# An attention and expert layer in float32: fewer warming products, a later table load, a wider key rotation and shared copies of the row maxima

### What does this kernel compute?

```python
# x: (2, 1024, 128); the same normalised xn feeds both branches
xn = layernorm(x)                                   # no scale, no shift
# first branch: 16 heads of 8
q, k, v = xn @ wq.T + bq, xn @ wk.T + bk, xn @ wv.T + bv
q = q * cos + rotate_half(q) * sin                  # over the 8 of each head
k = k * cos + rotate_half(k) * sin
first = softmax(q @ k.T / sqrt(8)) @ v @ wo.T + bo
# second branch: 8 heads of 128, 8 experts each, the best 2 chosen by sigmoid gates
q2, k2 = einsum(xn, q_w), einsum(xn, k_w)
v2 = sum_e gate_v[..., e] * (xn @ v_w[h, e])
ctx = softmax(q2 @ k2.T / sqrt(128)) @ v2
second = sum_{h, e} gate_o[..., h, e] * (ctx[h] @ o_w[h, e])
out = x + first + second
```

### What was edited?

It does five things. The first warming group has 11 products in place of 14, and the group of 6 behind the biases is gone. The activation that loads ScalarE's table for the exponential stands behind the rounding of the queries, not between the moves of the two token halves; the rounding of the tokens (`x_hi`) moves from between the two key roundings to behind the gates' exponentials in `BEFORE`. The second key half is rotated in one piece of four tiles. VectorE forms the rest of the first key half, copies the first tile of queries into `q_t`, forms the rest of the second half and copies the second tile. Last, VectorE takes two of the four row copies in the groups 0, 2 and 3, and not in group 0 alone.

```diff
-WARM, WARM_MORE = 14, 6
+WARM = 11
+SHARED = (0, 2, 3)
...
         move_tokens(0)
-        act.activation(primed[:, :], eps_s[:, :], ACT.Exp)
         move_tokens(1)
         round_queries()
+        act.activation(primed[:, :], eps_s[:, :], ACT.Exp)
...
         for c in range(2):
             round_keys(c)
-            if c == 0:
-                round_tokens(0)
...
         def put_rows(g):
-            for j in range(GH if g else GH // 2):
+            for j in range(GH // 2 if g in SHARED else GH):
...
+            if item == ("I", NT - 2):
+                round_tokens(0)
...
             wait(pe, st_freed, n - SINGLES + 1)
+            for k, g in enumerate(SHARED):
+                if g and n == ST_AT["rows", g] + SINGLES:
+                    pe.wait_ge(rows_shared, k + 1)
...
         put_bias(keys_at[0][:, HALF:WIDE], NT // 2 - NQ, QRY)
-        keep_warm(WARM_MORE)
...
-                pe.wait_ge(q_spread_first, 1)
+                pe.wait_ge(q_spread_first, 2)
...
-                if g == 0:
-                    pe.wait_ge(rows_shared, 1)
+                if g in SHARED:
+                    pe.wait_ge(rows_shared, SHARED.index(g) + 1)
...
-            ts = slice(t, t + 2)
+            ts = slice(t, t + 2 if t < NT // 2 else NT)
...
         turn_keys(4)
-        turn_keys(6)
         add_turned(1)
-        for c in range(2):
-            split_keys(c)
+        split_keys(0)
...
-        for j in range(GH):
-            rows = slice(j * SLOT, (j + 1) * SLOT)
-            ins = dve.tensor_copy(q_t[rows, 0, j, :], tokens_at[0][rows, 0:QS])
-        ins.then_inc(q_spread_first, 1)
+        for t in range(NQ):
+            at = slice(t * P, (t + 1) * P)
+            for j in range(GH):
+                rows = slice(j * SLOT, (j + 1) * SLOT)
+                ins = dve.tensor_copy(q_t[rows, 0, j, at], tokens_at[0][rows, at])
+            ins.then_inc(q_spread_first, 1)
+            if t == 0:
+                split_keys(1)
...
-        def share_rows():
-            n = ST_AT["rows", 0]
+        def share_rows(g):
+            n = ST_AT["rows", g]
...
-                ins = dve.tensor_copy(q_t[row, 0, j, :], st_at(n)[row, 0:QS])
+                ins = dve.tensor_copy(q_t[row, g, j, :], st_at(n)[row, 0:QS])
...
         for b in range(BEATS):
+            if b % NT == ROWS_BEAT + 1 and b // NT + 1 in SHARED:
+                share_rows(b // NT + 1)
             beside(BESIDE[b])
```

More of the change, by code:

```diff
@@ L801, in room @@
             if n == 0:
-                pe.wait_ge(k_read, NT // 2)
+                pe.wait_ge(k_read, 3)
             return d_at(n)
@@ L1075, in projected @@
                 return heads(keys_at[0][:, HALF:HALF + 2 * P].rearrange("p (t n) -> p t n", t=2))
-            at = (t - NT // 2) * P
-            return heads(keys_at[1][:, at:at + 2 * P].rearrange("p (t n) -> p t n", t=2))
+            return heads(keys_at[1].rearrange("p (t n) -> p t n", t=NT // 2))
         def turn_keys(t):
             dve.wait_ge(keys_projected, min(t // 2, 2) + 1)
-            ts = slice(t, t + 2)
+            ts = slice(t, t + 2 if t < NT // 2 else NT)
             turn(projected(t), heads(turn_a[:, ts, :]), heads(turn_b[:, ts, :]), ts).then_inc(k_read, 1)
@@ L1092, in add_turned @@
             ts = slice(c * NT // 2, (c + 1) * NT // 2)
-            dve.wait_ge(k_read, (c + 1) * NT // 4)
+            dve.wait_ge(k_read, c + 2)
             dve.tensor_tensor(turn_a[:, ts, :], turn_a[:, ts, :], turn_b[:, ts, :], ALU.add).then_inc(k_rotated, 1)
@@ L1297, in _ @@
             if n == shared:
-                share_rows()
+                share_rows(0)
             if item[0] == "X" and n > shared + GATE_SKIP:
```

### What does the profiler show before the change?

The page is one execution under the profiler, slowest core; times in us unless marked ns, Lnnn a source line. Parts: engine busy times, 40 slices in busy tenths (PEclk is TensorE's granted clock), DMA queues, the critical chain, the costliest instruction groups (busy, mean ns, idle before and its releaser), DMA issues.

```text
span 276.6 us, 4551 instructions; the slowest of 8 cores (275.0 to 276.6 us)
## 1 busy us (share of the span) xinstructions
PE 262.3 (95%) x1530; PEld 208.3 (75%) x1530; DVE 216.1 (78%) x623; ACT 156.3 (57%) x385; POOL 162.8 (59%) x115
## 2 busy tenths in 40 slices
PE   8988899898998999999999999999999999999982
PEld 8877676565675667878888788888888888888771
DVE  5798999699583636768987887987987888788476
ACT  2464897968769665736635634643653653461700
POOL 2462900413501750798597597597687868559870
PEclk9999999999999999999999999999999999999999
DMA  4800000020000201310211202202012002002000
GB/s 123 224 27 0 0 2 1 0 78 0 2 0 2 76 1 44 111 56 23 77 23 55 77 1 76 62 17 76 19 60 76 0 4 76 1 0 78 0 0 19
DMA packets 3480, 10.84 MB, mean 39 GB/s; under 512 B 385, under 2 KB 898, under 8 KB 3330
## 3 DMA queue, kind: packets, MB, share of 16 engines
q1 hardware_dynamic: 3312, 10.49, 12.4%
q10 hardware_dynamic: 146, 0.07, 0.1%
HBM read 10.43 MB, written 0.13 MB: 38 GB/s over the span
## 4 chain that ended last, share of the span: by engine, by line
PE 74%; DVE 10%; ACT 5%; POOL 4%; issue 4%; DMA 1%; POOLq 0%; DVEq 0%; ACTq 0%
PE psum L814 15%; PE psum L816 14%; PE psum L815 14%; PE psum L919 7%; PE psum L992 5%; PE psum L975 5%; DVE max_pad L1183 5%; PE psum L831 4%; PE psum L692 3%; PE psum L880 2%; POOL p_sum L419 2%; ACT prod L588 2%; ACT q_t L575 1%; DVE acc L1208 1%; DMA raw_o<-in_wo 1%
## 5 line engine op out<-in xcount | busy, mean ns | idle before, releaser
L588 ACT ACTIVATE prod<-psum,gates 128x128 f32<-128x128 f32 x192 | 54.6, 371 | 47.8 <-PE psum L816 47.8
L1208 DVE SCALAR_TENSOR_TENSOR v_f<-psum,gates,v_f 128x128 f32<-128x128 f32 x256 | 69.6, 342 | 6.0 <-PE psum L816 6.0
L814 PE MATMUL psum<-wv_hi,x_hi 128*128 128x512 f32 x128 | 56.8, 444 | 0.9 <-ACT q_t L575 0.9
L816 PE MATMUL psum<-wv_lo,x_hi 128*128 128x512 f32 x128 | 50.5, 395 | 0.0
L815 PE MATMUL psum<-wv_hi,x_lo 128*128 128x512 f32 x128 | 50.3, 393 | 0.0
L1183 DVE TENSOR_REDUCE max_pad<-psum 128x1 f32<-128x1024 f32 x32 | 38.2, 1217 | 7.3 <-PE psum L831 7.2
L633 ACT ACTIVATE prob<-psum 128x512 f32<-128x512 f32 x64 | 34.5, 604 | 10.9 <-PE psum L992 10.7
L1206 DVE TENSOR_SCALAR v_f<-psum,gates 128x128 f32<-128x128 f32 x64 | 19.5, 347 | 26.3 <-PE psum L816 26.2
L1208 DVE SCALAR_TENSOR_TENSOR acc<-psum,go,acc 128x128 f32<-128x128 f32 x128 | 34.5, 343 | 1.9 <-PE psum L816 0.7
L402 POOL TENSOR_TENSOR part<-prod 128x768 f32<-128x768 f32 x16 | 29.4, 1840 | 10.5 <-ACT prod L588 10.5
L372 POOL TENSOR_TENSOR wv_lo<-raw_v,wv_hi 128x1024 fp32r<-128x1024 f32 x8 | 19.1, 2394 | 24.6 <-ACT wv_hi L555 15.6
(11 more groups left out here) (157 smaller groups left out, 474.0 us busy)
## 6 DMA issues: line engine op xcount, KB each, us to landing
raw_v<-in_wv SPq DMA_DIRECT2D x8, 512.0 KB, 4.0
raw_o<-in_wo SPq DMA_DIRECT2D x8, 512.0 KB, 3.9
wqk_s<-in_wqk SPq DMA_DIRECT2D x1, 1024.0 KB, 7.6
x_all<-in_x SPq DMA_DIRECT2D x2, 256.0 KB, 3.5
w_in_s<-in_w_in SPq DMA_DIRECT2D x1, 256.0 KB, 5.0
out<-acc SPq DMA_DIRECT2D x1, 128.0 KB, 1.7
rest_s<-in_rest_in SPq DMA_DIRECT2D x1, 69.0 KB, 1.9
turns_s<-in_turns ACTq DMA_DIRECT2D x1, 64.0 KB, 4.8
```

The source lines that it names most:

```text
L588: ins = act.activation(prod[:, t, e, :], bank[:, e * P:(e + 1) * P], ACT.Copy, scale=gates[:, col:col + 1])
L814: pe.matmul(bank, l_hi, r_hi, start=True, stop=False)
L816: return pe.matmul(bank, l_hi, r_lo, start=False, stop=True)
L1208: ins = dve.scalar_tensor_tensor(out=outs[side], in0=src, scalar=g, in1=outs[side], op0=ALU.mult, op1=ALU.add)
```

### What were the times without the change?

| | before |
|---|---|
| median of 3 runs | 278.63 us (278.4 to 278.64) |
| the profiled execution | 278.37 us, span 276.6 us on its slowest core |
| spans of the 8 cores | 275.0 to 276.6 us |
| busy: TensorE products | 262.3 us, 95% |
| busy: VectorE | 216.1 us, 78% |
| busy: GpSimd | 162.8 us, 59% |
| busy: ScalarE | 156.3 us, 57% |
| mean granted TensorE clock of the cores | 0.994 to 0.999 |

### What happened to the run time?

The edit hardly moved the run time (-0.43%).

The changed kernel takes 277.28 us (median of 4 runs, 277.07 to 277.67), the kernel before 278.54 us (median of 4): a ratio of 0.9957, with a 95% interval of 0.9940 to 0.9974. That is 1.26 us off, where 1.65 was forecast.

What follows compares the result with a forecast made beforehand. The prediction took TensorE as the limit behind the first third, so earlier gains reach the end. It summed 0.6 (start) + 0.75 (group 3) + 0.3 (group 2), about 1.65 us off, to 277.0 us, range 276.2 to 278.1.

Steps and rivals of the forecast that it cites:

- That what is gained early reaches the end: Behind the first third TensorE is the limit, 95% busy, so what the start and the beats give should reach the end.
- The start 1.2 us earlier at the first maximum: In the start, tokens wait for ScalarE's second root, not the second warming group; the first maximum comes some 1.2 us earlier.
- The table load of ScalarE to leave this path: In the start, the table load was to leave the path through ScalarE's move of tokens; no size of its own.
- The wide rotation and the back-to-back roundings to add 0.1 us: In the start, the wide rotation and the key roundings back to back were to add about 0.1 us of gain.
- The loss on ScalarE of about 0.6 us: Token rounding (1.03 us) ahead of the queries' spread, where ScalarE never pauses, leaves first exponentials only some 0.6 us gain.
- Group 3, 0.75 us: At group 3's row copies VectorE is idle; two copies in place of four end TensorE's wait about 0.75 us earlier.
- Group 2, 0.3 us from ScalarE's earlier exponentials: In group 2 VectorE's copies end later than ScalarE's four did; only ScalarE's exponentials start earlier, counted as 0.3 us.
- The way to a slower kernel: Biases and projections at TensorE's slow pace, group 2 copies delaying VectorE's maxima: about 279.3 us; slower by over 0.2%: 0.06.

### Why the direction was right and the size too large

The main cause of the gain is the removed warming. The warming products stood in TensorE's program ahead of the first real work: the first half of the tokens was normalised at 7.33 us on core 0, and TensorE got to it at 9.61, behind them. In what follows, the first move of tokens is ScalarE's copy of that turned half out of PSUM, the first maximum is VectorE's first reduction over the keys, and stamps are start times as the median of the eight cores of one profile. With only the warming cut in the kernel before and all else left, the kernel took 277.20 us (ratio 0.9948, 0.9928 to 0.9968), no more than the whole change's 277.28 us (0.9957, 0.9940 to 0.9974). By the stamps this one edit ends the beats 1.11 us earlier, of the 1.25 us of the whole change. With the warming put back in the changed kernel it took 278.18 us, the first maximum came at 22.30 us and not 21.22, and the beats ended 1.12 us later. The parts of the change that remain nearly cancel each other by the stamps: 0.8 us won by sharing the rows of group 3, 0.2 by the wide rotation, and 0.4 and 0.3 lost by the moved token rounding and the split copies of queries.

Which of the two warming groups mattered was not run apart. On core 0 of the kernel before, the second group's 12 passes take 1.34 us. With that much taken off each core's first move of tokens, it would start at most 0.2 us later than in the changed kernel's 4.80 us behind the first statistics of `x`; so, by this estimate, cutting the second group alone would have given most of the gain.

**That what is gained early reaches the end, TensorE being the limit there: right.** Behind the row copies of group 3 every kernel takes 22.0 us to the end of the beats, and from there to the end of the span 168.1 to 168.6 us.

**The start 1.2 us earlier at the first maximum: right in kind, too large; it was 0.87.** Two terms of it were off, the move of tokens and what lies between it and the maximum. The first is the move of tokens, which was to wait only for ScalarE's second square root; it was forecast to start 1.2 us earlier. On core 0, which the forecast read, it went from 10.09 to 8.73 us, but the median of the eight cores went from 9.81 to 8.82, 0.99 us. Before, this start came 3.10 or 3.11 us behind the end of the first warming group and differed from core to core by 1.1 us (9.09 to 10.20); after, it is 4.79 or 4.80 us behind the first statistics of `x` on every core. So it now hangs on when `x` arrives, and in the profile after those statistics began at 4.03 us, 0.2 later than in the one before (3.84); in the profiles of all the kernels they began at 3.71 to 4.03, as medians of the cores. Nor would a still earlier move help much: VectorE finishes the normalisation of the second half only 0.07 or 0.08 us before it starts the query rotation.

**The table load of ScalarE to leave this path: it was never on it.** In the kernel before, ScalarE waited 1.03 us for TensorE behind the load, and with the load left in its place and only the warming cut, it still did, and the first maximum came at 20.95 us.

**The wide rotation and the back-to-back roundings to add 0.1 us, and nothing for the new order of VectorE's copies: this step failed.** From the first move of tokens to the first maximum it took 12.28 us before and 12.40 after, a loss. The rotation itself helped by more than forecast: from the query rotation to the rounding of the second key half, 6.01 us became 5.82, in every kernel with the wide rotation and in none without it, though no run has it alone. The roundings back to back gave nothing: with the token rounding between them again, the second key rounding started as early. What failed was the term put at nothing, the order of VectorE's copies. Eight copies of 128 elements take 2.37 us where four of 256 took 1.71, and the first four stand in front of the rest of the second key half. With the copies whole again, the distance was 12.06 us, 0.34 less, and the kernel took 276.95 us. The Trainium skill, on the page "VectorE: DVE Perf Modes", section "The TRN2 errata", gives VectorE's copies from PSUM to SBUF a cost of 120 cycles plus, where no faster mode applies, one per element at 0.96 GHz, an estimate of 0.26 and 0.39 us for these two sizes. The trace agrees in kind, with 0.28 to 0.31 and 0.40 to 0.44 us from start to start. Two copies of 128 elements take some 0.16 us more than one of 256 (2.37 less 1.71 us, over four), and that fixed part is paid once more with every split.

**The loss on ScalarE of about 0.6 us, from the first maximum to the first exponential: right in kind, too large; 0.4 was measured.** The token rounding of 1.04 us stands in a stretch without a pause for ScalarE. From first maximum to first exponential it was 12.11 us before and 12.51 after. With the rounding alone put back between the key roundings, it was 12.10 us and the kernel took 276.53 us, the fastest of all that were run. That the forecast of 0.6 us gained at the first exponential came close to the measured 0.47 is partly luck: the gain before it was set 0.3 us too large and the loss 0.2 too large.

**Group 3, 0.75 us: right, 0.79 measured.** TensorE stood still for the copies and VectorE was idle. With ScalarE alone copying this group again, the kernel took 277.77 us and the beats ended 0.81 us later than in the changed kernel.

**Group 2, 0.3 us from ScalarE's earlier exponentials: this step failed; it gave nothing.** In the changed kernel VectorE first finishes a reduction and ends its two copies at 67.62 us on core 0, 1.87 us behind ScalarE's first row copy, where ScalarE's four alone had taken 1.53 us. TensorE's next score products need them and start at 67.77, and ScalarE, which is done early, waits 0.73 us for those products. An engine that gets to its next task sooner is worth nothing while that task's input hangs on a copy that ends no earlier. Without the sharing in this group, the stretch from the row copies to VectorE's first `v_f` product took 12.64 us against 12.66, and the kernel took 276.91 us (ratio 0.9947, 0.9932 to 0.9961). Of the 0.4 us by which the forecast gain of 1.65 us was over the measured 1.26, this term is 0.3 and the start (0.47 gained for the 0.6 forecast) is the rest.

**The way to a slower kernel, biases and projections at TensorE's slow pace with fewer warming passes, did not come; its 279.3 us was not worked out from rows.** On core 0 of the changed kernel the pace was slow for longer: all 22 warming passes took 5.06 us, about 0.22 each, and the biases 2.06 us where they had taken 1.46. The tokens were turned by 8.55 us all the same, and ScalarE was bound to its second root until 8.83. The projections then ran at the fast pace, 1.58 us for 8 passes, 1.57 before. The slack that the warming had filled was larger than what the slow pace took, on every core of this profile. It was not on every core of every kernel: with the token rounding back between the key roundings, `x` came early on core 4 (statistics at 3.42 us), the biases took 2.05 us, and the first move of tokens started 5.16 us behind the statistics, 0.36 late.

The sum, by the stamps and the runs: 0.99 for the warming, 0.19 for the rotation and 0.79 for group 3, less 0.34 for the split copies and 0.40 for the token rounding, is 1.23 us; the stamps show 1.25 and the times 1.26. Most of these terms are stretches of the same two profiles, so the sum had to come near 1.25; what tests the terms are the kernels with one part put back.

### What carries over to other kernels?

Warming products stand in front of what follows them in TensorE's program: count them up to the time at which the first real operand is ready, on every core, since the start may then hang on their pace and not on the data. Work moved away from one engine's path has to go where that engine has a pause; in its old place, between two key roundings, the token rounding cost nothing, and in its new one 0.4 us. In this kernel splitting copies to fill a wait of 0.59 us with 1.18 us of them lost 0.34 us, and sharing copies between two engines paid (0.79 us) where the second engine was idle when they came and gave nothing where it was not. Before splitting or sharing, compare the wait with the copies put into it and their fixed cost, and look at what the second engine does then.

### What was not expected of the hardware?

The first 22 warming passes, on an all-zero tile, are the same work on every core, and in the changed kernel they took 4.09 us on the fastest core and 5.06 on the slowest. On core 3 they took 4.17 us and on core 0 5.06:

```profile
1.20 4.17 PE L697 MATMUL psum<-m_pad 128*128 128x128 f32 x22 [1.20 <-DVE m_pad L1031]
5.21 1.46 PE L702 MATMUL psum<-b_in_s,one_row 128*128 128x512 f32 x4
```

The pace goes from about 0.22 us a pass to about 0.11, at a point that differs between the cores, while the profile's granted clock reads 1.00 (2.4 GHz) in every stretch of the start. In the kernel before, the first 28 passes took 4.78 to 5.90 us, and the first move of tokens followed 3.10 or 3.11 us behind their end on every core: this is why its start scattered over the cores by 1.1 us. The Trainium skill, "TensorE: Matmul & The Clock Gate", section "What's actually happening", says that the number of matmuls at the low clock changes from run to run of one kernel, and section "Wait — 56ns, not 53.3ns?" of the same page that starts lie about twice as far apart while the array is cold (106.7 against 55.6 ns at 128 columns). By that, the slow pace seen here would be the array at the low clock, and the traces agree in the ratio and in the scatter (core 0 took 5.06 us for the 22 passes in the changed kernel, and 4.27 in the one with whole query copies). But each pass here takes twice the page's time at either pace, and the granted clock of these rows reads 2.4 GHz throughout, so they show the pace and not the clock.
